# Eight-layer transformer block on Trainium2: the second experts' stage computes two chosen experts of each token, with rows sorted by expert through HBM and weights gathered by tile

## The chip, the cores and the metric

The kernel runs on all eight NeuronCores of one Trainium2 chip. Each core has its own 8 of the 64 batches (128 tokens of 128 numbers each) and all weights. No core talks to another. The metric is the device time of the slowest core in microseconds. A run gives one time; a profile shows one execution on the slowest core.

## The reference, cut to what matters

Eight residual layers follow one another on x (64, 128, 128): attention, experts, attention, experts, attention, experts, attention, a quantised feed-forward. The fourth, the second experts' layer, is the one that changes:

```python
router_logits = x_flat @ gate_w                       # 8 experts
router_probs = softmax(router_logits)
top_k_probs, top_k_idx = top_k(router_probs, 2)
top_k_probs = top_k_probs / sum(top_k_probs)
gate_up = einsum('nd,edh->enh', x_flat, gate_up_w)    # every expert, 128 -> 2 x 256
hidden = silu(gate_up[..., :256]) * gate_up[..., 256:]
expert_out = einsum('enf,efd->end', hidden, down_w)   # 256 -> 128
output = sum(take(expert_out, top_k_idx) * top_k_probs)
```

x_flat is the layer-normalised x. Only two of the eight experts' outputs enter each token's sum. All is float32.

## The kernel before

The program is eight phases, one for each layer: 0 attention, 1 experts, 2 attention, 3 experts, 4 attention with tanh, 5 mixture, 6 attention, 7 the quantised layer. x of all eight batches stays in SBUF (k.x) from first to last, and so do the weights. Each phase gives four lists of steps, one for each engine (TensorE, ScalarE, VectorE, GpSimd), and a number of heads: preparing steps that are put between the last steps of the phase before. `order_of_steps` writes the one order that every engine follows; an engine goes through its instructions strictly in this order, and semaphores order the engines among each other. SyncE (SP) has a list of its own: the loads of x and all weights at the start, and, once phase 2 has given its last x, the load of w6 (phase 6) over w2, then the stores of the output.

```python
for i in range(layer.steps):
    j = i - (layer.steps - early)
    if j >= 0:
        order.append((p + 1, "head", j))
    order.append((p, "step", i))
```

Here early is the number of heads less LATE, those that stand after the last step. So head j of phase 3 comes ahead of a step of phase 2.

Phase 2 (`attention`, layer 1) has two head groups for each batch, 19 steps; x of batch b is ready at step 2b + 4 (project "out", line 237, then VectorE at 530 and 532). Its VectorE work is the softmax with a mask (lines 631 to 653).

Phase 3 before (`experts`, layer 1) is dense. For each batch: layer norm (norm_begin, norm_rstd on GpSimd, norm_end), transpose of x (`turn_x`, line 1089), copy by ScalarE (1151), logits (1101), softmax on VectorE and GpSimd (`Router`: shift at 999 and 1001, exponential as a power on GpSimd at 1005, then ten small dependent instructions on VectorE, 1015 to 1039). Then a unit for each expert: `product_up` (1114) of four 128x128 matmuls, Silu on ScalarE (1177), the product on VectorE (1213), `product_down` (1126) of two matmuls, and VectorE adds it to x times the token's gate (1226). The gates of the experts not chosen are 0. 8 batches by 8 experts are 64 units; up products run one unit ahead, down products two behind. It has 6 heads.

Phase 4 (`tanh_attention`) has 7 heads: norm of batches 0 and 1, transpose (782), k and q products (791). Its steps begin with scores (811).

## Time and profile before

| | us |
|---|---|
| median of 3 runs | 785.04 |
| lowest, highest | 783.63, 842.88 |
| the profiled execution, its own time | 784.53 |
| its span on the slowest core (5) | 783.0 |
| spans of the eight cores | 776.8 to 783.0 |

Times in the rows are microseconds from the span's start unless marked ns. Engines: PE is TensorE (PEld its weight loads), DVE is VectorE, ACT is ScalarE, POOL is GpSimd, SP is SyncE; SPq is SyncE's issue of a DMA. L1114 is line 1114 of the kernel. A float32 matmul leaves two records, a transpose one, so "x8" for product_up is four matmuls. PEclk is the granted TensorE clock as a share of 2.4 GHz. In the timeline a row is start, duration, engine, line, operation, output and input, and in brackets the idle time before it.

### The profile page before, as it was taken

What the parts mean: (1) busy time and instruction counts of PE and PEld (TensorE: products, weight loads), DVE (VectorE), ACT (ScalarE), POOL (GpSimd) and SP (SyncE); (2) the same over time, 40 slices, a digit from 0 to 9 for tenths busy, and PEclk for the clock granted to TensorE, in tenths of its full rate; (3) what the DMA queues carried; (4) which work ended last, traced back from release to release, by engine and by line L of the source; (5) the groups of instructions that cost most, each with busy time, mean ns of one, the idle gap of its engine ahead of it and who ended that gap; (6) DMA issues with size and microseconds to landing.
All of it is one profiled execution on the core that took longest, in us unless ns stands there. A gap on an engine that the chain in (4) does not pass through costs nothing.

```text
span 783.0 us, 18448 instructions; the slowest of 8 cores (776.8 to 783.0 us)
## 1 busy us (share of the span) xinstructions
PE 711.4 (91%) x5797; PEld 601.0 (77%) x5797; DVE 483.5 (62%) x1381; ACT 385.6 (49%) x984; POOL 132.7 (17%) x218
## 2 busy tenths in 40 slices
PE   6998999989999799999999998798999999999854
PEld 5676999877788699999888887576777777677632
DVE  2898477698888667665334334573545656755673
ACT  2676333265565432223433433344877767666620
POOL 2210232200000121220001002651002111201110
PEclk9999799999999999999999999799999999999995
DMA  6930000000000020000000000000000000000000
GB/s 200 332 132 3 1 1 2 2 1 2 1 1 2 2 108 2 2 3 2 1 2 1 2 1 2 1 1 1 1 2 2 1 2 8 1 2 8 1 8 7
DMA packets 4373, 16.72 MB, mean 21 GB/s; under 512 B 684, under 2 KB 3309, under 8 KB 3514
## 3 DMA queue, kind: packets, MB, share of 16 engines
q1 hardware_dynamic: 4138, 15.48, 5.9%
q8 instruction: 51, 0.84, 0.4%
q14 instruction: 40, 0.33, 0.1%
q10 hardware_dynamic: 144, 0.08, 0.0%
HBM read 15.03 MB, written 0.52 MB: 20 GB/s over the span
## 4 chain that ended last, share of the span: by engine, by line
PE 67%; DVE 12%; issue 12%; ACT 5%; POOL 3%; DVEq 1%; DMA 0%; POOLq 0%; ACTq 0%
PE banks L1114 8%; PE banks L297 5%; PE banks L1126 4%; PE banks L791 4%; PE banks L237 4%; PE banks L834 3%; PE banks L219 3%; PE banks L226 3%; PE banks L223 2%; PE banks L275 2%; PE banks L320 2%; POOL r_ex L1005 2%; PE banks L811 2%; PE banks L784 2%; PE banks L1348 2%
## 5 line engine op out<-in xcount | busy, mean ns | idle before, releaser
L1114 PE MATMUL banks<-part_xn_t,w 128*128 128x128 f32 x768 | 104.2, 280 | 0.3 <-DVE part_h L1213 0.3
L1114 PEld LDWEIGHTS banks<-part_xn_t,w 128*128 128x128 f32 x768 | 95.8, 196 | 1.2 <-issue 1.2
L64 POOL TENSOR_SCALAR rstd<-moments 128x1 f32<-128x1 f32 x64 | 12.2, 190 | 457.3 <-DVE moments L58 457.0
L1126 PE MATMUL banks<-w,part_h 128*128 128x128 f32 x512 | 74.7, 279 | 0.0
L297 PE MATMUL banks<-constants,part_probs 128*77 128x128 f32 (+1 forms) x512 | 72.9, 278 | 0.2 <-issue 0.2
L297 PEld LDWEIGHTS banks<-constants,part_probs 128*77 128x77 f32 (+1 forms) x512 | 60.4, 148 | 9.4 <-issue 7.6
L1126 PEld LDWEIGHTS banks<-w,part_h 128*128 128x128 f32 x512 | 64.8, 192 | 0.9 <-issue 0.2
L1005 POOL TENSOR_TENSOR r_ex<-constants,r_shifted 128x8 f32<-128x8 f32 (+1 forms) x24 | 50.9, 2119 | 82.1 <-DVE r_shifted L1001 82.1
L642 DVE TENSOR_REDUCE part_peak<-banks 128x4 f32<-128x820 f32 (+1 forms) x48 | 44.8, 933 | 26.2 <-PE banks L275 21.3
L1226 DVE SCALAR_TENSOR_TENSOR x_all<-banks,part_gates,x_all 128x128 f32<-128x128 f32 x128 | 44.4, 347 | 22.0 <-PE banks L1126 16.9
L473 ACT ACTIVATE part_probs<-banks,part_minus_peak 128x205 f32<-128x205 f32 x128 | 53.4, 433 | 2.4 <-DVE part_minus_peak L651 2.4
L1177 ACT ACTIVATE part_silu<-banks 128x256 f32<-128x256 f32 x64 | 24.5, 383 | 52.2 <-PE banks L1114 45.7
L444 ACT ACTIVATE part_probs_t<-banks 77x512 f32<-77x512 f32 x64 | 37.9, 592 | 21.5 <-PE banks L297 21.3
L552 DVE TENSOR_TENSOR part_probs<-part_probs,part_recip 128x820 f32<-128x820 f32 (+1 forms) x48 | 45.1, 939 | 3.4
L450 ACT ACTIVATE part_probs_t<-banks 77x512 f32<-77x512 f32 (+1 forms) x64 | 38.0, 593 | 6.3 <-PE banks L297 6.3
L66 POOL TENSOR_TENSOR rstd<-rstd,constants 128x1 f32<-128x1 f32 x64 | 36.3, 567 | 10.1 <-POOL rstd L64 0.9
L834 PEld LDWEIGHTS banks<-v,part_probs_t 78*128 78x128 f32 x256 | 32.2, 192 | 7.4 <-issue 7.4
L834 PE MATMUL banks<-v,part_probs_t 78*128 78x65 f32 x256 | 32.2, 269 | 0.0
L549 DVE RECIPROCAL part_recip<-part_total 128x8 f32<-128x8 f32 (+1 forms) x64 | 12.0, 188 | 32.4 <-ACT part_probs L473 30.2
L324 PE MATMUL banks<-part_probs_t,part_v 77*64 77x128 f32 x256 | 28.8, 293 | 2.6 <-ACT part_probs_t L450 2.5
L275 PE MATMUL banks<-part_k_t,part_q_t 64*128 64x205 f32 x256 | 31.1, 360 | 0.0
L1213 DVE TENSOR_TENSOR part_h<-banks,part_silu 128x256 f32<-128x256 f32 x64 | 27.0, 421 | 6.1 <-ACT part_silu L1177 5.2
(242 smaller groups left out, 1562.4 us busy)
## 6 DMA issues: line engine op xcount, KB each, us to landing
w<-in_w SPq DMA_DIRECT2D x1, 3076.0 KB, 24.1
w<-in_w SPq DMA_DIRECT2D x1, 2064.0 KB, 12.9
w<-in_w SPq DMA_DIRECT2D x1, 2060.0 KB, 15.4
w<-in_w SPq DMA_DIRECT2D x1, 2049.5 KB, 28.3
w<-in_w SPq DMA_DIRECT2D x1, 2049.0 KB, 9.4
w<-in_w SPq DMA_DIRECT2D x1, 1160.0 KB, 30.2
x_all<-in_x SPq DMA_DIRECT2D x4, 128.0 KB, 7.0
out_x<-x_all SPq DMA_DIRECT2D x4, 128.0 KB, 1.7
```

The costliest lines, as they stand in the source:

```text
L275: last = nc.tensor.matmul(score[:, r, c * NK:(c + 1) * NK], q_t[par][rows, ch * S:(ch + 1) * S], k_t[par][rows, ch * NK:(ch + 1) * NK], st ...
L297: last = nc.tensor.transpose(pt[part][0:height, j * 128:(j + 1) * 128], p[:, r, keys], k.ident)
L444: nc.scalar.activation(probs_t[0:C, 0, :], pt[0][0:C, :], ACT.Copy).then_inc(t0_free, 1)
L450: nc.scalar.activation(probs_t[0:height, 1, :], pt[1][0:height, :], ACT.Copy).then_inc(t1_free, 1)
L473: last = nc.scalar.activation(p[:, r, c * NK:(c + 1) * NK], score[:, r, c * NK:(c + 1) * NK], ACT.Exp, bias=minus_peak[:, h:h + 1], scale= ...
L552: nc.vector.tensor_tensor(p, p, recip[0][:, :].rearrange("p (r s) -> p r s", r=2).unsqueeze(3).to_broadcast([S, 2, SL, NK]), ALU.mult).the ...
L642: nc.vector.tensor_reduce(peak[:, :].rearrange("p (r s) -> p r s", r=2), heads_of(raw, NK), AX, ALU.max).then_inc(peak_done, 1)
L834: last = nc.tensor.matmul(pv[:, r, c * VD:(c + 1) * VD], probs_t[gg][:, r, c * S:(c + 1) * S], v[vp][:, gg * HG + 2 * c + r, :], start=Tru ...
L1005: self.nc.gpsimd.tensor_tensor(self.ex, self.k.euler[:, 0:1].to_broadcast([128, self.e]), self.shifted, ALU.pow).then_inc(self.r.ex_ready, 1)
L1114: last = nc.tensor.matmul(up[n % UPS][:, j * 128:(j + 1) * 128], w_in[:, col:col + 128], xn_t[b % 2][:, :], start=True, stop=True)
L1126: last = nc.tensor.matmul(down[m % 2][:, i * 128:(i + 1) * 128], h[m % 4][:, (2 * i + c) * 128:(2 * i + c + 1) * 128], w_out[:, (u * PER + ...
L1226: nc.vector.scalar_tensor_tensor(out=row, in0=down[m % 2][:, i * 128:(i + 1) * 128], scalar=gates[bb % 2][:, e:e + 1], in1=row, op0=ALU.mu ...
```

## The change

`experts` is no longer used in phase 3; `chosen_experts` takes its place. It works in two halves of four batches. Each half: norm, transpose and logits for each batch as before; then the softmax and the choice give for each token two experts (`hot`) and their shares. `count` adds up on TensorE how many rows each expert has; `positions` (VectorE, nine instructions) gives each of the 1024 rows its place in a list sorted by expert, every expert's part rounded up to 128 rows, and `owners` (four) the expert of each of the 15 blocks of 128 rows. `scatter` (GpSimd) writes the normalised rows to these places in HBM with eight indirect DMAs; SP's `load_slots` reads all 15 blocks back; `fetch` (GpSimd, one indirect DMA of 128 rows of 3072 bytes for each block) gathers the weights of the block's expert from a table in HBM. For each block TensorE transposes the rows (`turn_slot`), ScalarE copies (`slot_out`), then product_up, Silu, product and product_down follow as before; ScalarE (first half) or VectorE (second half) copies the result to SBUF, SP stores it to HBM (`store`), GpSimd gathers both rows of each token (`gather`, eight indirect DMAs) and VectorE adds them to x with their shares (`combine`). The phase has 14 heads and 32 steps. The second half's gather and combine stand in phase 4's steps. Four of phase 4's seven heads now stand after the last step of phase 3 (LATE). SP's load of w6 stands behind the new loads and stores. Two jobs of `apart` move from steps 8 and 10 to 1 and 3 of phase 2; several semaphores are shared (`k.pieces`). The weights w3 are no longer loaded into SBUF but copied into the table in HBM.

```diff
-    JOBS = {0: {}, 1: {8: 0, 10: 1}, 3: {0: 2, 1: 3, 2: 4}}[layer]
+    JOBS = {0: {}, 1: {1: 0, 3: 1}, 3: {0: 2, 1: 3, 2: 4}}[layer]
...
+def chosen_experts(k, z, phase, me, prev, sb, sem):
...
+    BLOCKS = (2 * HALF * 128 + E * 127) // 128
+    N = 2 * BLOCKS
+
+    FIRST_STEP = 14
+    BEGIN, END, TURN = [0, 2, 4, 6, 8, 10, 12, 14], [1, 3, 5, 7, 9, 11, 13, 16], [2, 4, 6, 8, 10, 13, 14, 17]
+    LOGITS, SHIFT, CHOOSE = [3, 5, 7, 9, 12, 15, 17, 19], [3, 5, 7, 9, 12, 16, 18, 20], [4, 6, 8, 10, 13, 17, 20, 22]
+    COUNT, PLAN, SCATTER = [11, 24], [11, 25], [12, 25]
+    IN_SIX = 5
+    FIRST_FETCH, FETCH = 13, FIRST_STEP + 2
+    GATHER = FIRST_STEP + 20
+    COMBINED = [FIRST_STEP + n for n in (27, 27, 28, 29)]
+    STORES = [(0, 5), (5, 10), (10, BLOCKS)]
+    PLAN_LINKS = 18
+    RING, FLIGHT = 8, 4
...
+    def fetch(pool, n):
+        f, i = divmod(n, BLOCKS)
+        pool.wait_ge(plan, PLAN_LINKS * (f + 1))
+        if n == 0:
+            pool.wait_ge(table_in, 64)
+        if n >= FLIGHT:
+
+            pool.wait_ge(weights_in[n % FLIGHT], 16 * (n // FLIGHT))
+        if n >= RING:
+            pool.wait_ge(down_full, n - RING + 1)
+        nc.gpsimd.indirect_dma_start(weights[n % RING][:, :], None, table[:, :], bass.IndirectOffsetOnAxis(ap=owner[f][:, i:i + 1], axis=0))\
+          .then_inc(weights_in[n % FLIGHT], 16)
+
+    def scatter(pool, f):
+        pool.wait_ge(plan, PLAN_LINKS * f + 14)
+        pool.wait_ge(table_in, 64)
+        if f > 0:
+            pool.wait_ge(kept_in, 16 * 2 * HALF * f)
+        for b in range(HALF):
+            for j in range(2):
+                c = 2 * b + j
+                nc.gpsimd.indirect_dma_start(kept[f][:, :], bass.IndirectOffsetOnAxis(ap=place[f][:, c:c + 1], axis=0), xn[f][:, b, :], None)\
+                  .then_inc(kept_in, 16)
+
+    def gather(pool, f):
+        pool.wait_ge(y_stored, 16 * len(STORES) * (f + 1))
+        if f > 0:
+            pool.wait_ge(y_in, 16 * 2 * HALF * f)
+        for c in range(2 * HALF):
+            nc.gpsimd.indirect_dma_start(slots[f][:, c, :], None, made[f][:, :], bass.IndirectOffsetOnAxis(ap=place[f][:, c:c + 1], axis=0))\
+              .then_inc(y_in, 16)
...
+    def turn_slot(pe, n):
+        f, i = divmod(n, BLOCKS)
+        pe.wait_ge(slots_in, 16 * (f + 1))
+        if n == 0:
+            take(pe, 7)
+        else:
+
+            pe.wait_ge(slot_ready, n)
+        nc.tensor.transpose(turned_slot, slots[f][:, i, :], k.ident).then_inc(slot_turned, 1)
...
+    def tensor_step(pe, n):
+        if n == 0:
+            turn_slot(pe, 0)
+            turn_slot(pe, 1)
+            product_up(pe, 0)
+        if n + 1 < N:
+            product_up(pe, n + 1)
+        if n + 2 < N:
+            turn_slot(pe, n + 2)
+        tensor_routing(pe, FIRST_STEP + n)
+        if n >= 2:
+            product_down(pe, n - 2)
...
+    def pool_routing(pool, t):
+        for b in range(NB):
+            if t == BEGIN[b]:
+                norm_root(pool, b)
+            if t == SHIFT[b]:
+                router.exponential(pool, b)
+        for f in range(2):
+            if t == SCATTER[f]:
+                scatter(pool, f)
+        if t == FIRST_FETCH:
+            for n in range(RING):
+                fetch(pool, n)
+        if FETCH <= t < FETCH + N - RING:
+            fetch(pool, t - FETCH + RING)
+        if t == GATHER:
+            gather(pool, 0)
...
+    me.heads, me.steps = FIRST_STEP, N + 2
...
-LATE = {5: 2, 6: 7}
+LATE = {4: 4, 5: 2, 6: 7}
...
+            k.chosen.clear(sp)
+            k.chosen.load_slots(sp, 0)
+            k.chosen.store(sp, 0, 0)
+            k.chosen.load_slots(sp, 1)
+            for f, part in ((0, 1), (0, 2), (1, 0), (1, 1), (1, 2)):
+                k.chosen.store(sp, f, part)
             sp.wait_ge(*layers[2].x_ready(NB - 1))
             load(6, k.w2[:, 0:a["w6"].shape[1]], a["w6"])
```

The numbers in BEGIN to GATHER are times t: heads are 0 to 13, step n of phase 3 is 14 + n. `positions` runs on VectorE at PLAN, `owners` at PLAN + 1; positions end with plan at 14, owners with 18 (a second time 32 and 36).

## Rows read from the trace of the kernel before

**Rows 1.** The page: busy time by engine, and the exponential on GpSimd

```profile
PE 711.4 (91%) x5797; PEld 601.0 (77%) x5797; DVE 483.5 (62%) x1381; ACT 385.6 (49%) x984; POOL 132.7 (17%) x218
...
L1005 POOL TENSOR_TENSOR r_ex<-constants,r_shifted 128x8 f32<-128x8 f32 (+1 forms) x24 | 50.9, 2119 | 82.1 <-DVE r_shifted L1001 82.1
```

**Rows 2.** Windows: length, busy time of PE, PEld, DVE, ACT, POOL, PEclk, DMA, GB/s

```profile
183.00:264.00 81.00, 76.15 (x654) 64.47 (x653) 70.45 (x143) 48.48 (x108) 4.43 (x12) 0.99 0.01 2
264.00:275.50 11.50, 9.53 (x88) 8.78 (x88) 2.68 (x7) 5.37 (x9) 1.65 (x1) 0.91 0.01 1
275.50:369.80 94.30, 93.43 (x816) 91.66 (x815) 64.30 (x257) 27.27 (x77) 17.48 (x23) 1.00 0.07 24
```

**Rows 3.** The chain that ended last, 150 to 400 us: start, duration, what

```profile
236.48 2.02 PE banks L237 x16
...
250.71 2.02 PE banks L237 x16
...
262.78 3.60 PE banks L237 x16
...
272.67 1.09 PE banks L1114 x8
...
304.05 0.89 PE banks L1114 x8
305.39 0.89 PE banks L1114 x8
```

**Rows 4.** Timeline, 360 to 398 us: a copy and PE after it, a transpose and its copy

```profile
367.71 0.43 ACT L872 ACTIVATE part_k_t<-banks 128x308 f32<-128x308 f32 x1 [0.43 <-PE banks L791]
...
368.25 0.97 PEld L791 LDWEIGHTS banks<-part_x_t,w 128*128 128x128 f32 x8 [0.34 <-issue]
...
370.83 0.33 PE L782 MATMUL banks<-constants,xn 128*128 128x128 f32 x1
...
371.25 0.28 ACT L868 ACTIVATE part_x_t<-banks 128x128 f32<-128x128 f32 x1 [1.14 <-PE banks L782]
```

**Rows 5.** Timeline of VectorE, 262 to 284 us: norm and one choice

```profile
263.48 0.34 DVE L72 TENSOR_SCALAR xn<-x_all,moments,rstd 128x128 f32<-128x128 f32 x1
...
276.66 0.28 DVE L56 BATCH_NORM_STATS2 stats<-x_all 128x6 f32<-128x128 f32 x1
...
277.14 0.16 DVE L1015 TENSOR_REDUCE r_total<-r_ex 128x1 f32<-128x8 f32 x1
...
278.70 0.42 DVE L1213 TENSOR_TENSOR part_h<-banks,part_silu 128x256 f32<-128x256 f32 x1 [0.17 <-DVE r_index L1022]
...
280.18 0.17 DVE L1039 TENSOR_REDUCE part_gates<-r_weighed 128x8 f32<-128x16 f32 x1
```

**Rows 6.** Timeline, 255 to 300 us: the tail of the attention

```profile
268.24 1.09 PE L328 MATMUL banks<-part_probs_t,part_v 77*64 77x128 f32 x16 [0.99 <-ACT part_probs_t L450]
...
270.03 0.23 DVE L1001 TENSOR_SCALAR r_shifted<-banks,r_peak 128x8 f32<-128x8 f32 x1
...
270.40 1.65 POOL L1005 TENSOR_TENSOR r_ex<-constants,r_shifted 128x8 f32<-128x8 f32 x1 [10.38 <-DVE r_shifted L1001]
...
273.59 1.95 PE L237 MATMUL banks<-w,part_o_t 128*128 128x128 f32 x16
```

**Rows 7.** SP's issue of the w6 load (timeline), the output's stores (page, KB, us to landing)

```profile
276.48 0.34 SPq L1981 DMA_DIRECT2D w<-in_w  x1
...
out_x<-x_all SPq DMA_DIRECT2D x4, 128.0 KB, 1.7
```

**Rows 8.** Windows with DMA at work, columns as in rows 2

```profile
20.00:30.00 10.00, 8.82 (x69) 6.39 (x69) 8.69 (x21) 7.30 (x16) 1.88 (x4) 1.00 1.00 335
...
282.00:284.00 2.00, 2.00 (x20) 2.00 (x20) 1.17 (x5) 0.77 (x2) 1.16 (x1) 1.00 0.96 402
```

**Rows 9.** Timeline, 360 to 398 us: first scores of phase 4's steps 0 and 3

```profile
369.79 1.10 PE L811 MATMUL banks<-part_q_t,part_k_t 64*78 64x128 f32 x16
...
384.53 0.87 PEld L811 LDWEIGHTS banks<-part_q_t,part_k_t 64*78 64x78 f32 x16 [0.17 <-issue]
```

More of the change, by code:

```diff
@@ L1281, in mixture @@
     SUBS = 4
-    n0 = NB * phase
+    n0 = norms_ahead(NB, phase)
     xn_t = [sb(f"xn_t{i}", [128, 128]) for i in range(2)]
@@ L2006, in _ @@
             load(7, k.w7_raw[:, 768:768 + z.f], a["L3_ffn_w_down"])
-            for p, w in ((2, k.w2), (3, k.w3), (4, k.w4), (5, k.w5)):
+            for p, w in ((2, k.w2), (4, k.w4), (5, k.w5)):
                 load(p, w[:, :], a[f"w{p}"])
+            load(3, k.w3[:, :], a["w3"][:, 6144:6152])
+            k.chosen.fill_table(sp)
             sp.wait_ge(k.ones_in, 2)
```

318 lines of the change are left out of this document (308 added, 10 removed).

## The prediction

> **What bounds the kernel now.** First the page's head [rows 1]: TensorE is busy 91% of the span, the others 62% or less. Then the windows of three stretches [rows 2]: in the experts' stage, 275.5 to 369.8 us, PE is busy 93.4 of 94.3 us; before it, in the second half of the second attention, PE 76.2 and VectorE 70.5 of 81 us, so both are nearly full; in the attention's tail, 264 to 275.5 us, both have gaps. Then PE in the experts' stage [rows 3]: product_up starts every 1.34 us, 0.89 of it four up products, the rest two down products. 64 such units are 86 us of the 97.2 from the first up product at 272.6 to the next stage's scores at 369.8 [rows 3, 9]. What the stage costs is PE's work; DMA is idle there but for one load.
>
> **What is removed.** 64 units become 30 blocks (BLOCKS 15, twice). One matmul is two records, a transpose one, and a record takes 1.34/12 = 0.112 us of PE. A block has 12 + 1 records, 1.45 us by PE's work alone. But the block hangs on a chain: turned_slot has one bank, so in a step product_up (0.89), then turn_slot, ScalarE's copy, and only then the next product_up. [Rows 4] show such a chain: the transpose 0.33 us, ACT starts 0.10 later and takes 0.28, PE follows an ACT result about 0.11 later: 0.82. So a step is 0.89 + 0.82 = 1.71 us, the down product (0.45) inside it. Ends: 1.45 and 2.1 (if a wait of ScalarE comes on top). I take 1.71: 30 steps 51.3 us.
>
> **What moves into the attention.** The heads of the stage grow from 6 to 14, so the routing of batches 0 to 3 (with batch 4's norm) falls on steps 5 to 15 of the attention. On VectorE a choice is 11 dependent instructions; in [rows 5] the first of the old ten starts at 277.14 and the last ends at 280.35, 0.42 of it a product of the stage in between: 2.8 us for ten, 3.1 for eleven. With the statistics (276.66 to 277.14, 0.5), normalisation 0.34 and shift (two instructions, 0.5) a batch costs 4.4 us. Four of them, batch 4's norm 0.85 and three tables 0.6 are 19.1 us, less 1.7 that the old heads did there: 17.4. VectorE's idle time in 183 to 264 us is 81 - 70.45 = 10.5 us [rows 2], and part of it is forced (it waits for the out projection each second step). So the attention grows: at least 3 us (if the waits overlap), at most 14; I take 8. This moves nothing off PE, which had hidden that work in the experts' stage.
>
> **First round trip.** In the old times of [rows 6], the last out projection without the early up product would end near 274.6, so PE runs dry at 282.6. GpSimd's scatter(0) stands behind exponential(4), whose logits are PE's after the value product of 268.24: logits at 269.3, shift to 270.3, exponential to 272.05, norm_root 0.7. Scatter starts at 272.7 + 8 = 280.7. It is eight indirect DMAs of 64 KB, one behind another on GpSimd. The trace has no DMA issued by GpSimd, so their issue time c is unknown. Nearest rows: SP's DMA issue 0.34 us [rows 7], GpSimd's own exponential 1.65 [rows 6]. These are a cheap and a dear instruction; the descriptor work of 128 rows is nearer the dear one, and I take c = 1.1, ends 0.34 and 2.1 (the page's mean of the exponential is 2.12 [rows 1]). Eight take 8.8, to 289.5. The last lands 1.7 later, as the 128 KB store of the output does [rows 7]: 291.2. Then SP's load_slots of 983 KB. The old w6 load, issued at 276.48, reached 402 GB/s only in 282 to 284; 20 to 30 us shows 335 as a mean over ten [rows 7, 8]. 983 KB at 335 GB/s are 2.9 us, with a start and an end of some 1.5 each 5.5 to 6; beside four weight fetches of 393 KB it is 7: 298.2. Turn and copy 0.9: first up product at 299.1. PE idles 16.5 us. Bounds 8 and 28 by c and the load.
>
> Of a 64 KB transfer the Trainium skill (DMA: Bandwidth & Descriptors, on measured bandwidth) says that it keeps the DMA engines busy 0.95 us, and that smaller ones are dominated by their descriptors. No row here has that form. By it a c under 0.95 would gain nothing; the sum at c = 0.95 would be near 799 us, and the cheap end of the rival below would not be reached.
>
> **Second round trip.** It is meant to be hidden by the first half's blocks, and isn't, by the order on GpSimd. fetch(15) stands at its step 9 and waits for plan 36, which only owners(1) gives, on VectorE in step 12; scatter(1) stands behind fetch(15) and fetch(16). Counted from step 11's start on PE: h(11) ready at 1.1, nine instructions of positions at 0.3 to 3.8, h(12) 0.4, four of owners to 5.4, two fetches to 7.6, eight scatters to 16.4, landed 18.1, load_slots(1) 6 (less beside it) 24.1, turned 24.9. product_up(15) would be due at 3 x 1.71 = 5.1. PE idles 19.8 us more. PE needs slots_in in program order (turn_slot(15) in step 13), so nothing of the second half covers it.
>
> **Smaller terms.** gather(0) stands behind fetch(26) and ahead of fetch(27): from the end of step 20, 10c = 11 us and 3 for the fetch to land, and product_up(27) is due 5 steps = 8.5 us later: 5.5 us. After each idle stretch the clock: at 262.8 the same 16 records took 3.60 us where they take 2.0 [rows 3] and the granted clock, 0.99 before it, is 0.91 in 264 to 275.5 [rows 2], so part of that time at 1.2 GHz, after gaps of some 1 us; 2 us each, 4. Choices of batches 5 to 7 hold VectorE 3.1 us inside 1.71 us steps, h being allowed to be 2 steps late: 1 each, 3. The next stage's last four heads, hidden before, now follow alone: 4.4, and 1.2 for the last block's silu and product. The fetches need 393 KB in 1.71 us, 230 GB/s, under the 335 of the window [rows 8]; with c = 1.1 they go ahead of PE: nothing. gather(1) and combine(4): store 2.5, eight gathers 8.8, landing 1.7 are 13 us; VectorE asks for them in the next stage's step 3, 4.4 + 14.7 us on (scores at 369.8 and 384.5 [rows 9]): nothing, unless c is over 1.8. Of VectorE's 64 additions into x 48 go: off PE's path, it is idle for 30 of the 94.3 us [rows 2]. The apart jobs moved to steps 1 and 3 are the same PE work where PE is as full: nothing, 1 us either way. The w6 load, later on SP, is for stage 6: nothing.
>
> **The sum.** 299.1 + 51.3 + 3 + 4 + 19.8 + 5.5 + 4.4 + 1.2 = 388.3, where the next stage began at 369.8: +18.5 us. The profiled execution ran 784.53 us (span 783.0), the median of the runs shown is 785.04, half a us more; 784.5 + 18.5 = 803.0 us.
>
> **Rivals.**
> *Cheap issue* (not slower): one mechanism, c. The two scatters, two fetches and the gather hold 28c; at c = 0.34 both gaps shrink by 18 x 0.76 = 13.7 and the gather's 5.5 goes: 784 us, no slower. It decides from c about 1.0 (then under 800.7). For it: SP's issue of 0.34; against: GpSimd is slow elsewhere, 1.65 us for eight powers a partition [rows 6]. Chance 0.25.
> *The round trips are hidden* (faster): if phase and scatter overlapped as meant, the first gap is only its bare latency (2c, landing, load, some 8.5 us after PE runs dry: 8 less), the second, its clock loss and the gather are covered: 803 - 8 - 19.8 - 2 - 5.5 = 768. For it: DMA and GpSimd are idle now [rows 1]; against: the program order above. Chance 0.12; just faster by 2%.
> *GpSimd is the bound* (slower still): c = 2.1. 18 more in the round trips, 10 in the gather, and a fetch each 2.1 us against a step of 1.71, some 8: 839 us. For it: exponential 1.65 to 2.12. Chance 0.13.
> That the change does less than it says cannot be: the number of blocks, 15 a half, is fixed in the code.
>
> **How the numbers follow.** The forecast, both gaps open at c from 0.8 to 1.4, has 0.5; its own range is 793 to 815. A measurement of this kernel tells about 2% from no change, 769.3 to 800.7 us. Faster: most of the hidden case, 0.10. Within 2%: the cheap issue and the lower part of the forecast (c under 1.0, or an attention stretched by 4 only), 0.25 + 0.10 and the rest of the hidden case: 0.37. Slower: the rest, 0.53. The range reaches down to the cheap issue and up to most of the dear one: 780 to 832.
>
> **What would show it.** The trace should have an indirect DMA on GpSimd about every 1.1 us in the scatters; PE empty for some 16 us before the first turn_slot and some 20 us between block 14 and block 15, released by the load of slots; the granted clock under 1 after each; up products 1.7 us apart in between; the second attention's out projections further apart than the 14.2 us of [rows 3]; GpSimd standing at fetch(15) until owners. I am wrong if the second gap is short, if c is under 0.7 or over 1.6, if the attention keeps its pace, or if the up products come slower than 2 us, bound by the fetches.

## The result and the profile after

The changed kernel takes 858.68 us (median of 4 runs, 853.11 to 863.21), the kernel before 784.82 us beside it. The ratio is 1.094, with a 95% interval of 1.079 to 1.109: slower by 9%, where the forecast was 803.0 us (780 to 832). The profiled execution took 853.11 us, its span on core 4 was 851.4 us; against 783.0 before, 68.4 us more. In some executions the cores of one die are granted a lower clock and the time is longer, and a ratio with an interval compares only executions without that.

The page of the kernel after: busy time by engine, the groups that are new, and the load of slots (KB, us to landing).

```profile
PE 699.3 (82%) x5431; PEld 582.2 (68%) x5431; DVE 469.1 (55%) x1351; ACT 382.4 (45%) x995; POOL 195.7 (23%) x286
...
L1503 PE MATMUL banks<-constants,part_slots 128*128 128x128 f32 x30 | 9.1, 305 | 46.9 <-DMA part_slots<-slots_x 46.3
...
L1463 POOL DMA_INDIRECT part_weights<-expert_rows,part_owner x30 | 28.8, 961 | 43.0 <-PE banks L1525 14.6
...
part_slots<-slots_x SPq DMA_DIRECT2D x2, 960.0 KB, 12.4
```

TensorE has only 12 us less to do than in [rows 1] and is busy 82% of a longer span instead of 91%. L1503 is turn_slot: TensorE idled 46.3 us ahead of it, for the two loads of slots. The windows of core 4 show where (columns as in [rows 2]): the attention with the routing in it (two of its periods), its end, the first gap, the first half's steps, the second gap, the second half's steps, the gather, the tail with the next stage's heads, and the next stage's first three steps.

```profile
229.20:248.30 19.10, 16.31 (x121) 14.29 (x122) 15.07 (x43) 9.20 (x23) 3.17 (x5) 0.86 0.00 0
248.30:267.60 19.30, 16.03 (x120) 14.03 (x121) 14.89 (x41) 8.98 (x22) 2.39 (x3) 0.89 0.01 2
...
264.00:298.30 34.30, 26.15 (x200) 22.29 (x196) 24.95 (x79) 12.00 (x24) 9.25 (x11) 0.83 0.03 9
298.30:320.70 22.40, 0.77 (x2) 0.38 (x3) 0.58 (x2) 0.28 (x1) 11.12 (x12) 0.50 0.55 166
320.70:350.20 29.50, 24.88 (x184) 22.76 (x183) 13.92 (x65) 12.23 (x41) 12.64 (x12) 0.94 0.42 130
350.20:377.80 27.60, 2.39 (x14) 2.21 (x14) 1.86 (x7) 0.72 (x3) 11.68 (x12) 0.58 0.42 124
377.80:396.90 19.10, 17.01 (x119) 15.62 (x118) 5.08 (x14) 6.35 (x23) 9.52 (x10) 0.89 0.63 180
396.90:407.60 10.70, 1.67 (x13) 1.48 (x14) 0.62 (x2) 0.51 (x3) 7.64 (x8) 0.76 0.40 119
407.60:429.60 22.00, 18.04 (x111) 16.82 (x111) 8.43 (x31) 4.46 (x15) 2.47 (x5) 0.80 0.32 93
429.60:451.60 22.00, 17.30 (x128) 13.16 (x127) 5.24 (x13) 7.21 (x11) 9.14 (x12) 0.82 0.26 97
```

Three stretches hold almost no work of TensorE: 22.4, 27.6 and 10.7 us. The timeline of core 4 gives the pieces: the attention's out projections (L243), a wait of VectorE for one of them, the first indirect DMA of scatter(0), and on both sides of the gaps the load and what waited for it.

```profile
210.79 2.02 PE L243 MATMUL banks<-w,part_o_t 128*128 128x128 f32 x16 [0.93 <-DVE part_k_t L514]
229.16 3.33 PE L243 MATMUL banks<-w,part_o_t 128*128 128x128 f32 x16
232.66 0.29 DVE L536 TENSOR_TENSOR part_y<-banks,part_ybias 128x128 f32<-128x128 f32 x1 [2.05 <-PE banks L243]
248.31 3.75 PE L243 MATMUL banks<-w,part_o_t 128*128 128x128 f32 x16 [0.63 <-DVE part_k_t L514]
...
292.61 1.24 POOL L1474 DMA_INDIRECT slots_x<-part_xn,part_place  x1 [0.35 <-issue]
294.16 0.96 POOL L1474 DMA_INDIRECT slots_x<-part_xn,part_place  x1 [0.30 <-issue]
...
319.41 0.45 PE L1503 MATMUL banks<-constants,part_slots 128*128 128x128 f32 x1 [21.15 <-DMA part_slots<-slots_x]
...
351.76 0.23 DVE L1451 TENSOR_SCALAR part_owner<-part_count_e,part_partition 128x15 uint32<-128x15 f32 x1
352.87 0.95 POOL L1463 DMA_INDIRECT part_weights<-expert_rows,part_owner  x1 [7.34 <-DVE part_owner L1451]
...
355.38 1.02 POOL L1474 DMA_INDIRECT slots_x<-part_xn,part_place  x1 [0.30 <-issue]
...
376.54 0.45 PE L1503 MATMUL banks<-constants,part_slots 128*128 128x128 f32 x1 [25.18 <-DMA part_slots<-slots_x]
```

Where [rows 3] have out projections 14.2 us apart, they are 18.4 and 19.2 apart now. An indirect DMA holds GpSimd for 0.96 us and the next starts 1.26 us after it, whether it moves 64 KB (L1474) or 384 KB (L1463). The chain that ended last names the loads themselves (start, duration):

```profile
304.05 15.12 DMA part_slots<-slots_x
...
364.36 2.24 DMA slots_x<-part_xn,part_place
366.66 9.64 DMA part_slots<-slots_x
```

At the gather the timeline shows ScalarE and VectorE standing, though what the program has them wait for is done.

```profile
397.85 0.27 PE L1503 MATMUL banks<-constants,part_slots 128*128 128x128 f32 x1
...
400.66 0.29 DVE L1633 COPY part_slots<-banks 128x128 f32<-128x128 f32 x1 [5.31 <-remote]
...
403.41 0.95 POOL L1482 DMA_INDIRECT part_slots<-slots_y,part_place  x1 [0.30 <-issue]
...
407.10 0.28 ACT L1563 ACTIVATE part_slot_t<-banks 128x128 f32<-128x128 f32 x1 [10.19 <-remote]
407.63 2.05 PE L1514 MATMUL banks<-part_slot_t,part_weights 128*128 128x128 f32 x8 [9.06 <-ACT part_slot_t L1563]
```

The turned slot was in PSUM by 398.2; ScalarE's copy of it ran at 407.10. "remote" is the profile's word for a releaser that it does not see on this core. All four cores of this die have such a stall (6.9 to 11.5 us, about up product 25), none of the other die has; there up product 27 waits 6.4 to 6.7 us for its weights instead. In the next stage the same happens again during gather(1), on this die only: its first and fourth scores are 22.0 us apart on core 4, 14.75 on core 0, as in [rows 9]. ScalarE's waits there:

```profile
441.05 0.60 ACT L880 ACTIVATE part_q_t<-banks 128x512 f32<-128x512 f32 x1 [3.11 <-remote]
446.83 0.28 ACT L874 ACTIVATE part_x_t<-banks 128x128 f32<-128x128 f32 x1 [5.18 <-remote]
```

The two stalls are most of why the cores of one die take 842.5 to 851.4 us and those of the other 826.4 to 839.6.

### The profile page after: what moved, and what is told of

Same layout as the page of the kernel before. It is cut to its first block, busy times and chain, and to the rows that moved or that the text cites. A ratio compares the mean times of both kernels' runs of the same rounds, so it can differ in the third digit from the quotient of the medians.

```text
span 851.4 us, 17795 instructions; the slowest of 8 cores (826.4 to 851.4 us)
## 1 busy us (share of the span) xinstructions
PE 699.3 (82%) x5431; PEld 582.2 (68%) x5431; DVE 469.1 (55%) x1351; ACT 382.4 (45%) x995; POOL 195.7 (23%) x286
## 3 DMA queue, kind: packets, MB, share of 16 engines
q1 hardware_dynamic: 17882, 21.38, 8.5%
## 4 chain that ended last, share of the span: by engine, by line
PE 49%; issue 24%; DVE 11%; ACT 4%; POOL 4%; DMA 4%; another core or an unknown queue 2%; DVEq 1%; SPq 0%; ACTq 0%; POOLq 0%
PE banks L303 4%; PE banks L797 4%; PE banks L840 3%; DMA part_slots<-slots_x 3%; PE banks L1514 3%; POOL r_ex L1013 2%; PE banks L225 2%; PE banks L326 2%; PE banks L281 2%; PE banks L261 2%; PE banks L232 2%; PE banks L817 2%; PE banks L790 2%; PE banks L330 2%
## 5 line engine op out<-in xcount | busy, mean ns | idle before, releaser
L303 PEld LDWEIGHTS banks<-constants,part_probs 128*77 128x77 f32 (+1 forms) x512 | 61.4, 150 | 11.5 <-issue 9.8
L648 DVE TENSOR_REDUCE part_peak<-banks 128x4 f32<-128x820 f32 (+1 forms) x48 | 44.8, 933 | 27.5 <-PE banks L281 20.9
L1514 PE MATMUL banks<-part_slot_t,part_weights 128*128 128x128 f32 x240 | 38.5, 311 | 15.3 <-ACT part_slot_t L1563 13.5
L1563 ACT ACTIVATE part_slot_t<-banks 128x128 f32<-128x128 f32 x30 | 8.3, 278 | 93.4 <-PE banks L1503 79.8
L1503 PE MATMUL banks<-constants,part_slots 128*128 128x128 f32 x30 | 9.1, 305 | 46.9 <-DMA part_slots<-slots_x 46.3
L1629 DVE TENSOR_TENSOR part_h<-banks,part_silu 128x256 f32<-128x256 f32 x30 | 12.5, 422 | 63.2 <-ACT part_silu L1584 62.9
L1514 PEld LDWEIGHTS banks<-part_slot_t,part_weights 128*128 128x128 f32 x240 | 33.7, 218 | 19.2 <-issue 18.9
L1463 POOL DMA_INDIRECT part_weights<-expert_rows,part_owner x30 | 28.8, 961 | 43.0 <-PE banks L1525 14.6
L1503 PEld LDWEIGHTS banks<-constants,part_slots 128*128 128x128 f32 x30 | 4.7, 156 | 47.5 <-issue 47.5
L1122 PE MATMUL banks<-part_xn_t,w 128*128 128x128 f32 x256 | 35.0, 281 | 0.0
L1134 PE MATMUL banks<-w,part_h 128*128 128x128 f32 x256 | 34.8, 279 | 0.1
L1122 PEld LDWEIGHTS banks<-part_xn_t,w 128*128 128x128 f32 x256 | 32.2, 197 | 0.4 <-issue 0.4
## 6 DMA issues: line engine op xcount, KB each, us to landing
w<-in_w SPq DMA_DIRECT2D x1, 2060.0 KB, 15.9
```

What stands on the lines that cost most here:

```text
L303: last = nc.tensor.transpose(pt[part][0:height, j * 128:(j + 1) * 128], p[:, r, keys], k.ident)
L648: nc.vector.tensor_reduce(peak[:, :].rearrange("p (r s) -> p r s", r=2), heads_of(raw, NK), AX, ALU.max).then_inc(peak_done, 1)
L1122: last = nc.tensor.matmul(up[n % UPS][:, j * 128:(j + 1) * 128], w_in[:, col:col + 128], xn_t[b % 2][:, :], start=True, stop=True)
L1134: last = nc.tensor.matmul(down[m % 2][:, i * 128:(i + 1) * 128], h[m % 4][:, (2 * i + c) * 128:(2 * i + c + 1) * 128], w_out[:, (u * PER + ...
L1514: last = nc.tensor.matmul(up[n % 3][:, j * 128:(j + 1) * 128], weights[n % RING][:, j * 128:(j + 1) * 128], slot_t[n % 2][:, :], start=Tru ...
```

## The experiments

All start from the changed kernel. My theory after the first look: several separate costs add up, namely the routing in a full VectorE, loads that are slowed by weight fetches beside them, GpSimd's issue of 1.26 us for each indirect DMA, and a stall of the other engines while GpSimd issues. Times of loads are from SP's issue to the first turn_slot, over the eight cores. "Gaps" below are TensorE's waits.

| run | time, us | ratio to the kernel before |
|---|---|---|
| all heads behind the attention | 878.65 (4 runs) | 1.116 (1.103 to 1.129) |
| half of the heads behind it | 862.53 (5 runs) | 862.53 / 785.89 = 1.098 |
| scatter(1) first | 853.02 (6 runs) | 1.085 (1.078 to 1.092) |
| no fetch after block 7 | 845.26 (3 runs) | read by its stages |
| long rows | 854.12 (2 runs) | read by its stages |
| four fetches ahead | 859.46 (4 runs) | 1.096 (1.093 to 1.099) |
| load alone | 858.14 (1 run) | 858.14 / 788.02 = 1.089 |
| turn ahead | 852.91 (5 runs) | 1.087 (1.082 to 1.092) |
| half of the scatter | 840.78 (1 run) | 840.78 / 785.89 = 1.070 |
| plain gather | 833.62 (1 run) | 833.62 / 785.52 = 1.061 |
| busy gaps | 864.37 (5 runs) | 864.37 / 785.52 = 1.100 |
| plain rows and busy gaps | 823.21 (1 run) | 823.21 / 785.89 = 1.047 |
| four edits together | 844.91 (5 runs) | 844.91 / 785.89 = 1.075 |

**All heads behind the attention.**

```diff
-LATE = {4: 4, 5: 2, 6: 7}
+LATE = {3: 14, 4: 4, 5: 2, 6: 7}
```

> The change with all 14 heads of the experts' stage moved behind the last step of the second attention. My theory (VectorE, filled by the routing of four batches, stretches the attention): its out projections return to 14.2 to 14.8 us apart and the last one ends at 275 to 278 us instead of 298.2. The heads then follow alone, one chain through GpSimd, VectorE and TensorE of 22 to 27 us, so scatter(0) starts at 300 to 306 instead of 292.6 and the first up product at 325 to 332 instead of 320.7; whole time 858 to 867 against 853 of the change. Rival: the attention was stretched by the two jobs moved to its steps 1 and 3 or by the later loads; then its out projections stay 17 us or more apart and its end stays behind 290. Rival: the stretched attention costs more than the routing alone; then the first up product comes before 320 and the time is under 850.

Out projections of core 5, timeline:

```profile
206.59 2.02 PE L243 MATMUL banks<-w,part_o_t 128*128 128x128 f32 x16 [0.59 <-DVE part_k_t L514]
220.80 2.02 PE L243 MATMUL banks<-w,part_o_t 128*128 128x128 f32 x16 [0.59 <-DVE part_k_t L514]
235.02 2.02 PE L243 MATMUL banks<-w,part_o_t 128*128 128x128 f32 x16 [0.59 <-DVE part_k_t L514]
```

They are 14.2 us apart and run at full clock: 2.02 us, where 16 records take 3.33 to 3.75 in the change. The attention ends at 271.8 to 276.7 us over the cores, not at 292.8 to 298.3. So the heads alone stretched it; the moved jobs did not. The heads by themselves then take not 22 to 27 us but 38 (scatter(0) at 312.9 on core 5), so the first up product comes at 338.5 and the time is over the 858 to 867 that I expected.

**Half of the heads behind it.**

```diff
-LATE = {4: 4, 5: 2, 6: 7}
+LATE = {3: 7, 4: 4, 5: 2, 6: 7}
```

> The change with heads 7 to 13 of the experts' stage behind the last step of the second attention and heads 0 to 6 in it. My theory (routing costs where VectorE is full, and costs more where it runs alone): the attention ends at 284 to 288 us, between 274.8 with all heads behind and 293 to 298 with all inside; scatter(0) starts at 303 to 307, 10 to 15 us later than in the change, whole time 862 to 868. Rival (the routing of the first batches is hidden, only the last ones stretch the attention): the attention ends below 280 and scatter(0) starts by 299.

The rival holds in its first half: the attention ends at 275.8 to 280.8 us, only some 4 us later than with none. But the other heads take 21 us alone, and scatter(0) starts at 296.9 to 301.9, where the change has 287.1 to 292.8. So heads 0 to 6 are cheap in the attention's last seven steps and dear in its full ones: in the change, where they stand in the steps before, those take 9.8 us longer than before (core 4 against core 5 before). But the place is not all: the last seven steps, which hold heads 7 to 13 in the change, take 9.1 us longer there. In either place heads cost less than alone. The time, 862.53 us, is in the range that I gave, though scatter(0) starts some 5 us sooner than I gave.

**Scatter(1) first.**

```diff
-        if FETCH <= t < FETCH + N - RING:
+        if FETCH <= t < FETCH + N - RING and t not in (23, 24, 25):
             fetch(pool, t - FETCH + RING)
+        if t == 25:
+            for n in (15, 16, 17):
+                fetch(pool, n)
```

> The change with scatter(1) ahead of fetch(15), fetch(16) and fetch(17) on GpSimd. My theory (the order on GpSimd is part of the second gap): scatter(1) starts as soon as positions(1) end, near 350.6 instead of 355.4 us, so 4.5 us sooner, and the wait of TensorE for the slots falls from 25.2 to 21 to 23 us, a part being given back because three weight fetches instead of two now run beside the load of slots; whole time 2 to 4 us less. Rival (the load of slots is bound by all the bytes that move beside it): the load takes as much longer as it starts sooner, the wait stays 24.5 to 25.5 us and the time within 1 us.

The wait at the second gap fell to 18.6 to 22.0 us from 20.7 to 25.2. The second load took 8.2 to 11.6 us instead of 7.3 to 9.9: on core 5 the load was issued 4 us sooner by the same first up product and took 2.1 us longer, as three fetches ran beside it: half was given back. The whole time is 5.7 us under the change's median, and the change's own runs are 10 us apart, so it shows the direction and no size.

**No fetch after block 7**, and **long rows**.

```diff
-        if FETCH <= t < FETCH + N - RING:
-            fetch(pool, t - FETCH + RING)
```

> The change without the weight fetches of blocks 8 to 29: these blocks use the weights of the first eight again (that part of the result is left out). Steps of 1.92 us stay, if they are bound by the chain of turned slots; they fall if they were bound by fetches. My theory for the second gap (the load of slots is slowed by fetches beside it): scatter(1) starts near 350.6, the load of slots takes 5 to 6.5 us instead of 9.6 and TensorE waits 16 to 18 us instead of 25.2; the first gap, which keeps its eight fetches, stays 15 us from issue to landing. Rival (the rows of 512 bytes are the cost of the load): the load still takes 9 to 10 us, the wait is 20 to 21. For the stall at gather(0): if it is the fetch behind the gather, as my prediction had it, it is gone; if ScalarE and VectorE stand for something else, they still stand 5 to 10 us on cores 4 to 7 and 1 us or less on cores 0 to 3.

```diff
-        sp.dma_start(slots[f][:, :, :], by_block(kept[f])).then_inc(slots_in, 16)
+        sp.dma_start(slots[f][:, :, :], kept[f].rearrange("(p i) d -> p i d", i=BLOCKS)).then_inc(slots_in, 16)
```

> The change with the load of slots read as 128 pieces of 7680 bytes instead of 1920 of 512 bytes (same bytes, but rows in another order, so the result of the stage is not the reference's). My theory (bytes of the fetches beside it): the load still takes 12 to 15 us in the first gap and 8 to 9.6 in the second; time within 4 us of the change's. Rival (the small pieces are the cost): 6 to 7 us in the first gap and 4 to 5 in the second, and the time falls by some 13 us, to 840.

Timeline of core 4 without later fetches, then with long rows:

```profile
352.03 0.36 SPq L1688 DMA_DIRECT2D part_slots<-slots_x  x1
...
358.07 0.45 PE L1503 MATMUL banks<-constants,part_slots 128*128 128x128 f32 x1 [17.29 <-DMA part_slots<-slots_x]
```

```profile
303.61 0.33 SPq L1690 DMA_DIRECT2D part_slots<-slots_x  x1
...
309.53 0.45 PE L1503 MATMUL banks<-constants,part_slots 128*128 128x128 f32 x1 [11.52 <-DMA part_slots<-slots_x]
```

Alone, the second load takes 5.8 to 6.3 us in its 512-byte pieces; the wait falls to 15.9 to 17.3. With long rows the first load takes 5.7 to 8.6 us beside the same fetches (8.8 to 15.4 before that), the second 6.0 to 8.7. The whole time fell by under 5 us and not by 13: the longest load had been core 4's, whose span fell by 14.3 us, to 837.1, and core 6 is the slowest now at 849.5. So neither theory alone: small pieces are slow only while others compete, and long ones are slowed little. Without later fetches the up products were 1.92 us apart as before, so fetches did not pace them. And the stall at the gather: gone on cores 0 to 3, where it was the late fetch; 2.6 to 5.5 us of it stays at one or two up products on cores 4 to 7, where it is something else.

**Four fetches ahead of scatter(0)**, and then **none beside the load**.

```diff
             if t == SCATTER[f]:
+                for n in range(FLIGHT if f == 0 else 0):
+                    fetch(pool, n)
                 scatter(pool, f)
         if t == FIRST_FETCH:
-            for n in range(RING):
+            for n in range(FLIGHT, RING):
```

> The change with fetch(0) to fetch(3) ahead of scatter(0) on GpSimd instead of behind it. My theory (bytes of the fetches slow the first load of slots, which takes 8.8 to 15.4 us over the cores where the second, with two fetches beside it, takes 7.3 to 9.9): scatter(0) starts 5 us later (four issues of 1.26 us), the load takes 7 to 9 us on every core, and the first up product comes 0 to 4 us sooner on the cores that had 15 us, 2 us later on those that had 9; whole time within 4 us of the change's. Rival (GpSimd's issue alone decides, the load's length is not due to the fetches): the load still takes 9 to 15 us and the first up product comes 5 us later on every core.

The load took 9.8 to 12.6 us, not 7 to 9: the four next fetches took the place of the first. That left open whether the load is slow by itself there. One line more, `pool.wait_ge(slots_in, 16)` ahead of fetch(4):

> The change with fetch(0) to fetch(3) ahead of scatter(0), and fetch(4) to fetch(7) behind a wait of GpSimd for the first load of slots, so that no fetch runs beside that load. My theory (the first load is long because of the fetches beside it; in the run with four fetches ahead the next four took their place): the load takes 6 to 6.5 us on all eight cores, as the second did with no fetch beside it (5.8 to 6.3), instead of 8.8 to 15.4; first up product 311 to 316 us; fetch(4) and (5) come in time for their blocks or cost 1 to 3 us there. Rival (the first load is slow by itself, being right behind the scatter of rows into the same memory): it still takes 9 us or more on most cores.

```profile
302.88 0.36 SPq L1693 DMA_DIRECT2D part_slots<-slots_x  x1
308.96 0.45 PE L1503 MATMUL banks<-constants,part_slots 128*128 128x128 f32 x1 [16.65 <-DMA part_slots<-slots_x]
```

That is core 7; on all eight it is 5.8 to 6.2 us. So the fetches beside it cost the first load 3 to 9 us. The first up product, at 310.0 to 315.5 us, comes hardly sooner than in the change (308.6 to 320.7), since the four fetches put 5 us ahead of the scatter.

**Turn ahead.**

```diff
+        early = n + 2 < N and n + 2 != BLOCKS
+        if early:
+            turn_slot(pe, n + 2)
         if n + 1 < N:
             product_up(pe, n + 1)
-        if n + 2 < N:
+        if n + 2 < N and not early:
             turn_slot(pe, n + 2)
```

> The change with turn_slot(n+2) ahead of product_up(n+1) on TensorE in each step (except at the border of the halves). My theory (a step of 1.92 us is the chain up product, turn, ScalarE's copy, next up product): up products come 1.45 to 1.6 us apart; 28 steps give 9 to 13 us, positions(1) and so the second wait's end move with them, whole time 840 to 846. Rival (the fetches, 1.26 us each on GpSimd and 393 KB, or VectorE's routing in the steps bound them): the distance stays at 1.8 to 1.95 us and TensorE waits for part_weights or for VectorE instead; time within 3 us.

Up products of core 0, second half and first half:

```profile
375.76 1.14 PE L1514 MATMUL banks<-part_slot_t,part_weights 128*128 128x128 f32 x8
377.29 1.06 PE L1514 MATMUL banks<-part_slot_t,part_weights 128*128 128x128 f32 x8
378.74 1.06 PE L1514 MATMUL banks<-part_slot_t,part_weights 128*128 128x128 f32 x8
```

```profile
326.96 1.07 PE L1514 MATMUL banks<-part_slot_t,part_weights 128*128 128x128 f32 x8
330.86 1.30 PE L1514 MATMUL banks<-part_slot_t,part_weights 128*128 128x128 f32 x8
333.01 1.92 PE L1514 MATMUL banks<-part_slot_t,part_weights 128*128 128x128 f32 x8
```

In the second half the chain was the limit: on core 0 up products 16 to 25 are 1.68 us apart on average, mostly 1.45 to 1.77 with one step of 2.7, where they were 1.92. In the first half products come 1.45 us apart and then 2.2 or 3.9, and 14 steps take 30.4 us as before (29.5): there the routing of batches 5 to 7 sets the pace (a logits product waits 1.97 us for VectorE at 330.0), and with it positions(1) and the second gap. And what the second half gains, the gather takes: the wait at up product 27 is 6.4 to 8.4 us on the die without the other stall, not 6.4 to 6.7. From the first up product to the next stage's scores that die has 101.7 to 104.4 us, 104.4 to 108.4 in the change: 3 us, not 9 to 13, and the time is 852.91 us and not 840 to 846.

**Half of the scatter.**

```diff
-            for j in range(2):
+            for j in range(1):
                 c = 2 * b + j
                 nc.gpsimd.indirect_dma_start(kept[f][:, :], ...
```

> The change with four instead of eight indirect DMAs in each scatter (the rows of each token's second expert are left out, so their blocks hold other rows). My theory (each indirect DMA is 1.26 us of GpSimd's time on the path): from scatter(0)'s start to the issue of the load of slots 6.4 us instead of 11.4, the same in the second half, TensorE's second wait 15.5 to 20 us instead of 20.7 to 25.2, whole time 9 to 11 us less, 843 to 849. Rival (the landing of the rows sets it, and the issue is hidden): under 2 us less in each gap.

From scatter(0)'s start to the load's issue it takes 6.3 to 6.4 us instead of 11.2 to 11.5, and the second gap is 16.3 to 20.4 us. Four DMAs are 5 us of the path in each half: the issue is on it in full. The time is 840.78 us in a single run, a little under the 843 to 849 that I gave; of that difference one run can say nothing.

**A plain gather.** One DMA of GpSimd with the same bytes:

```diff
-        for c in range(2 * HALF):
-            nc.gpsimd.indirect_dma_start(slots[f][:, c, :], None, made[f][:, :], bass.IndirectOffsetOnAxis(ap=place[f][:, c:c + 1], axis=0))\
-              .then_inc(y_in, 16)
+        nc.gpsimd.dma_start(slots[f][:, 0:2 * HALF, :], by_block(made[f])[:, 0:2 * HALF, :]).then_inc(y_in, 16)
```

> The change with the eight indirect DMAs of each gather replaced by one plain DMA of GpSimd with the same bytes (rows 0 to 1023 in their order: the rows are not those of the tokens, so the sum is not the reference's). My theory (the stall at gather(0) is the GpSimd queue: fetch(27) behind ten issues, and on cores 4 to 7 ScalarE and VectorE standing while GpSimd issues indirect DMAs back to back): the wait of 6.4 to 11.6 us at up product 27 falls under 2 us on all cores, first to fourth scores of the next stage come 14.7 us apart instead of 22, the time falls by 12 to 16 us. Rival (ScalarE and VectorE stand for instructions or for other traffic that is there anyway): cores 4 to 7 keep a stall of 4 to 11 us at the same place and 22 us between those scores.

No up product of the second half waits 2 us or more, on any core; first and fourth scores are 14.7 to 15.4 us apart on seven cores and 16.8 on core 0. At 833.62 us, 19 to 25 us less than the change where I gave 12 to 16, the stalls of both gathers are gone with the indirect DMAs. Not all of that is the stall: from up product 24 to 29 even the cores that never stalled took 17.1 to 18.0 us in the change, and all eight take 10.4 to 12.7 now, since the fetch behind the gather no longer waits for eight issues.

**Busy gaps.** In turn_slot, ahead of its wait:

```diff
+        if i == 0:
+            if n == 0:
+                take(pe, 7)
+            for j in range(150):
+                nc.tensor.transpose(k.psum[:, 7, 128 + j % 3 * 128:256 + j % 3 * 128], k.ident, k.ident)
```

> The change with 150 transposes of the identity on TensorE ahead of the two waits for slots (nothing reads them; about 16 us at full clock, inside gaps of 21 and 25 us). My theory (TensorE's granted clock falls because it stands idle in the gaps): the first three or four up products behind each gap take 1.13 us instead of 1.95 to 3.75, each gap gives back 3 to 4 us, whole time 845 to 848. Rival (the clock is low there for another reason, or the fall is not worth anything because other engines set the pace behind the gap): the same up products stay at 1.95 us or more, or the pace does not change; time within 2 us.

This run was made for the clock and showed the stall. The 150 transposes wait for nothing. Timeline of core 5, then of core 1:

```profile
295.20 17.51 PE L1501 MATMUL banks<-constants 128*128 128x128 f32 x150
315.01 0.30 PE L1508 MATMUL banks<-constants,part_slots 128*128 128x128 f32 x1 [2.29 <-DMA part_slots<-slots_x]
```

```profile
296.76 6.12 PE L1501 MATMUL banks<-constants 128*128 128x128 f32 x45
303.88 0.27 PE L1501 MATMUL banks<-constants 128*128 128x128 f32 x1 [1.00 <-issue]
304.63 0.54 PE L1501 MATMUL banks<-constants 128*128 128x128 f32 x3 [0.48 <-issue]
...
310.52 11.19 PE L1501 MATMUL banks<-constants 128*128 128x128 f32 x93 [0.26 <-issue]
```

Core 5 runs them in one row. Core 1, of the other die, runs 45, then gets one or a few at a time from 303 to 310 us, and then the rest. The same in the second gap; 6.9 to 11.7 us of such gaps on cores 0 to 3, none on cores 4 to 7. On this chip it is cores 0 to 3 whose up product waits 9.0 to 11.6 us for ScalarE at the gather (7.6 us on core 2, after its own instructions); in the profile of the change it was the other die. TensorE had nothing to wait for but its own instructions. On core 1 these gaps lie behind the scatter's eight issues (291.2 to 301.1 us), beside the fetches issued right after them (301.4 to 308.8). As to the clock: behind the first gap the up products ran at full clock on every core but core 6, and the first step took 3.3 us on core 5 (4.6 in the run with four fetches ahead), 4.3 on core 6 (4.7). Behind the second gap cores 4 to 7, which stood idle again for 5.5 to 8.1 us after their transposes, won at most 1 us; on cores 0 to 3, whose transposes lasted until the slots were there, the first two steps took 3.8 us instead of 4.6 to 5.8. So a busy gap gives back 0.3 to 2.0 us and not 3 or 4. Where transposes come too slowly and outlast the load they cost more than that: the time is 864.37 us (857.83 to 872.91), not 845 to 848.

**Plain rows in the busy gaps.** The same transposes, plain DMAs for scatters and gathers:

```diff
-        for b in range(HALF):
-            for j in range(2):
-                c = 2 * b + j
-                nc.gpsimd.indirect_dma_start(kept[f][:, :], ...
+        for j in range(2):
+            nc.gpsimd.dma_start(by_block(kept[f])[:, HALF * j:HALF * (j + 1), :], xn[f][:, :, :]).then_inc(kept_in, 16)
```

> The change with the 150 idle transposes ahead of the two waits for slots, and with plain DMAs of GpSimd (same bytes, rows in their own order, so the sum is not the reference's) in place of all row-wise scatters and gathers; the weight fetches stay. In the run with the transposes alone they came with gaps of 0.3 to 1.9 us between them (11.3 us in all on core 1), and only on the die whose cores also stood at the gather, while the indirect DMAs were under way. My theory (indirect DMAs of GpSimd hold up the supply of instructions of the other engines of that die): with the scatters gone the transposes run through, at 0.11 or 0.22 us each with under 2 us of gaps, on all eight cores, scatter(0) to the issue of the load takes 3 to 5 us instead of 11.4, no up product waits 5 us in the second half. Rival (the fetches alone do it, or a row of 150 transposes outruns its instructions in any case): 5 us or more of gaps remain on the slower die. The time itself says little here, as 150 transposes are longer than the shortened gap: 805 to 830.

```profile
291.80 1.79 POOL L1472 DMA_DIRECT2D slots_x<-part_xn  x2
...
297.75 17.33 PE L1496 MATMUL banks<-constants 128*128 128x128 f32 x150
```

Core 1 again, of a chip on which cores 4 to 7 were the ones that stood in the run with half the scatter. No core of either die has a gap between transposes now (TensorE's waits for nothing but its instructions sum to 0.7 us at most), though eight indirect fetches ran beside them; scatter to load is 4.2 us. So the gaps need the row-wise scatters; the fetches by themselves, at most five in a row here, do not make them. Whether it takes the scatter's eight issues or the row of twelve that they form with the fetches is not separated; at gather(1) eight alone are enough.

**Four edits together**, all computed: slots in HBM with each partition's 15 rows together, turn ahead, scatter first, gather(0) behind the last fetch.

```diff
+        nc.vector.tensor_scalar(block[:, :], row[:, :], -63.5, ROUND_128, ALU.add, ALU.add).then_inc(plan, 1)
...
-    by_block = lambda x: x.rearrange("(i p) d -> p i d", p=128)
+    by_block = lambda x: x.rearrange("(p i) d -> p i d", p=128)
...
-    GATHER = FIRST_STEP + 20
-    COMBINED = [FIRST_STEP + n for n in (27, 27, 28, 29)]
+    GATHER = FIRST_STEP + 24
+    COMBINED = [FIRST_STEP + n for n in (28, 28, 28, 28)]
```

> The change with four edits at once, all of it computed: slots kept in HBM as 15 consecutive rows for each partition (pieces of 7680 bytes in the load; three more small instructions in positions), turn_slot ahead of product_up, scatter(1) ahead of fetch(15) to (17), gather(0) behind the last fetch and its four combines in step 28. My theory (separate costs that add): load of slots 6 to 8.5 us in both gaps instead of 8.8 to 15.4 and 7.3 to 9.9, steps of the second half 1.5 us, no wait for weights at up product 27, together 13 to 20 us less: 836 to 846, so still slower than the kernel before by 6 to 8%. Rival (they share one limit, the GpSimd queue, so that what one gives the next takes back): 848 or more.

Loads of 5.9 to 9.0 and 6.3 to 9.2 us; 844.91 us, 13.8 less than the change and in the range, but one of the four moved its cost instead of removing it: from the last up product to the next stage's scores core 1 now takes 19.1 us, where it took 14.5, because the combines wait for the later gather. Still 7.5% slower than the kernel before.

## Why the prediction was wrong

The chances leaned the right way (slower 0.53), and each place that it named was there: both gaps, the order on GpSimd, the wait for weights at up product 27 (5.5 predicted, 6.4 to 6.7 on the die without the stall), c between its ends. The sizes were too small, and one mechanism was missing. On core 4, by the prediction's own steps:

| step | predicted | measured | miss |
|---|---|---|---|
| scatter(0) starts | 280.7 | 292.6 | +11.9 |
| scatter to issue of the load (8c + 1.7) | 10.5 | 11.4 | +0.9 |
| first load of slots | 7.0 | 15.4 | +8.4 |
| to the first up product | 0.9 | 1.3 | +0.4 |
| up products 0 to 14 (steps, clock, choices) | 28.9 | 29.5 | +0.6 |
| 14 to 15 (second gap) | 21.5 | 27.5 | +6.0 |
| 15 to 24 (steps, clock) | 17.4 | 19.1 | +1.7 |
| 24 to 29 (gather) | 14.0 | 20.4 | +6.4 |
| 29 to the next stage's scores | 7.3 | 12.3 | +5.0 |
| its first to fourth scores | 14.7 | 22.0 | +7.3 |
| the rest of the span | 398.5 | 399.8 | +1.3 |

The misses sum to 49.9 us, which is 68.4 less 18.5. The steps that failed, by size: the stretch of the attention (11.9 with the start), the first load of slots (8.4), the stall that the sum did not have (7.3 in the next stage), the gather (6.4), the second gap (6.0) and the tail (5.0).

1. **The stretch of the attention** was the step "at least 3 us, at most 14; I take 8". From the first to the last out projection it took 94.4 us before and 113.2 after: 18.8. My own sum of VectorE's added work had been 17.4; I then took VectorE's 10.5 idle us [rows 2] as room for it. They weren't room: VectorE stands there for the out projection, and that wait stays (2.05 us at 232.66), the longer as the projection itself runs at half clock. The heads behind the attention bring the old pace back. How much of the stretch is the clock and how much the work was not separated. The first out projection is another 2 us later on core 4 than on core 5 before, but over the eight cores it stands at 174.7 to 180.5 us before and 175.8 to 181.3 after, so most of that is a difference between cores.
2. **The loads of slots** were "7" and "6". I took 335 GB/s from a window with 2 MB loads [rows 8] and added 1 us for the fetches. Alone the load takes 6, as bare latency and bytes; beside fetches its 512-byte pieces get it 8.8 to 15.4. The window of the first gap moved 166 GB/s on average.
3. **The issue.** c was taken as 1.1 and is 1.26 (0.96 busy). The cheap issue (784) needed c below 1.0 and falls; so does GpSimd as the bound (839), as the fetches kept ahead but for one wait of some 2.5 us on cores 1, 5 and 7: the time passed that rival's by another way. Of the Trainium skill's 0.95 us for a 64 KB transfer (DMA: Bandwidth & Descriptors, measured bandwidth) I had made a floor for c. GpSimd's busy 0.96 us is near that number, but it is not the same quantity: a fetch of 384 KB holds GpSimd for the same 0.96 us, so it does not go by the bytes. All indirect DMAs here have 128 rows, so whether it goes by the rows was not tried.
4. **Round trips hidden** (768) falls outright: 22.4 and 27.6 us with TensorE empty.
5. **The stall while rows are scattered and gathered** was in none of the terms or rivals: I had gather(1) at "nothing, unless c is over 1.8", and counted for gather(0) only the fetch behind it. It costs the slower die 7.3 us in the next stage and some 3 of the 6.4 at gather(0). The other 3 to 4 are there on the cores without a stall too, which took 17.1 to 18.0 us from up product 24 to 29 and not 14: the weights came 6.4 to 6.7 us late, and of the steps behind them one or two took 2.9 us; the sum had a clock term for the two long gaps and none for this one.
6. **Steps** of 1.71 were 1.92: the chain is the one that I had, but TensorE follows ScalarE's copy by 0.24 us instead of 0.11 (the 0.11 is the start of a weight load, PEld in [rows 4]; the matmul itself starts at 368.29, 0.15 behind the copy), and the turn starts 0.96 into the up product and not 0.89. The turn ahead shows that the chain is the limit, though only for the second half; in the first the routing sets the pace as much.
7. **The tail** was taken at full clock and without waits. The window 407.6 to 429.6 has a granted clock of 0.80; the combines and the norm follow one another, and the next stage's first products take 1.83 and 1.61 us where they take 1.0 and 1.1 later. It is no matter of the stall: core 0 has 12.8 us there. No run was made for it alone.

What stays open: by which path the row-wise DMAs hold up the engines of one die and not of the other.

## What to carry to other kernels

Idle time of an engine in a dependent loop is not room: before work is moved into it, ask whether that engine waits there for a result, and if so do not count it as room. Here 17.4 us of moved work beside 10.5 us of idle time stretched the loop by 18.8; half of the heads, placed in the loop's last steps, cost 4. A round trip through HBM costs its issue (here 1.26 us for each indirect DMA of 128 rows), its landing, and a load that must be priced beside what runs at the same time, not by the best bandwidth of the trace. Leaving out more than half of the products (30 blocks for 64 units) saves only what they cost where they ran without a pause: 86 us of them became 58 us of blocks and 61 of nearly empty windows.

## What the runs showed of the hardware

While GpSimd issues eight indirect DMAs of 128 rows of 512 bytes in a row, or right behind them, the other engines of the core can stand with nothing to wait for but their own instructions. TensorE ran 45 transposes without any wait and then got one to five at a time with 0.3 to 1.9 us between them, for 7 us; ScalarE stood 10.2 us and VectorE 8.0 us at instructions whose inputs were ready. It struck all or most cores of one die and none of the other, the die differed from chip to chip, and plain DMAs of the same bytes did not do it. That the supply of instructions is what fails is a reading of this, and no trace shows a late refill. The page lists two instruction queues among the DMA queues of the core, with 48 packets of together 0.79 MB and 41 of 0.34 MB, so of 16 and 8 KB each. With that agrees what the Trainium skill says (Runtime: NRT & Kernel Launch, on instruction fetch mechanics): each engine has a small instruction memory that its sequencer refills block by block over a DMA queue of its own, mostly hidden. If the reading holds, it was not hidden here.

The load of 983 KB took 5.8 to 6.3 us alone; in the change it took 7.3 to 9.9 beside two indirect fetches of 384 KB, 8.8 to 15.4 beside four or more; in pieces of 7680 bytes beside the same fetches 5.7 to 8.7. The Trainium skill (DMA: Bandwidth & Descriptors, Queues, rings and completion order) has each DMA engine take turns between the queues by whole packets. That fits the gain of long pieces, though no trace here shows the turns: SP's queue has 17882 packets in the change and 14298 with long rows, 3584 fewer, which is twice the difference of 1920 and 128 pieces.
